# Attention scores from two fp32r parts in two 64-row tiles of the array, two heads at a time

## What was changed

`q` is split into two fp32r parts (HI, LO). The stack has three blocks of 16 rows, with the edge row and the two maximum rows 49 or 51 rows in all, so that the stacks of two neighbouring entries share one tile of 128 partitions, at rows 0 and 64. Exponent and maximum products therefore come from different halves of the rows. Two heads are scored at a time, at the even steps, and their four products of each kind are issued alternately; ScalarE and VectorE take both heads at the even step. Parts are stored with three DMAs and loaded with two (before: four and four), 4 bytes an element.

```diff
-STACK_LOADS = 5
+STACK_LOADS = 3
+STORES = 3
-MID, HI, LO = 0, 1, 2
-AT_MID, AT_HI, AT_LO, AT_LAST_HI, STORED = 0, 2, 5, 6, 7
+HI, LO = 0, 1
+AT_HI, AT_LO, AT_LAST_HI, STORED = 0, 2, 3, 4
-EDGE = 6 * DK
+EDGE = 3 * DK
+TILE_ROWS = P // 2
...
-        stack = [sb(f"stack{i}", [P, 2, NH, T], BF16) for i in range(RING)]
+        pair_stack = [sb(f"pair_stack{i}", [P, 2, NH, T], F32R) for i in range(RING // 2)]
...
+        def stack(r, start, stop):
+            return pair_stack[r // 2][r % 2 * TILE_ROWS + start:r % 2 * TILE_ROWS + stop, :, :, :]
...
-                store(MID, AT_MID, 2)
-                store(HI, AT_HI, 3)
+                store(HI, AT_HI, 2)
                 store(HI, AT_LAST_HI, 1)
...
-                sp.dma_start(stack[r][0:EDGE, KEY, :, :], parts[b, 0:EDGE, :]).then_inc(done, 16)
-                for at, first in ((0, AT_HI - 1), (2 * DK, AT_HI - 1), (4 * DK, AT_LO)):
-                    sp.dma_start(stack[r][at:at + 2 * DK, QUERY, :, :],
-                                 parts[b, first * DK:(first + 2) * DK, :]).then_inc(done, 16)
+                for side, first in ((KEY, AT_HI), (QUERY, AT_HI + 1)):
+                    sp.dma_start(stack(r, 0, EDGE)[:, side, :, :].bitcast(F32),
+                                 parts[b, first * DK:first * DK + EDGE, :]).then_inc(stack_loaded[r], 16)
...
+            def score_max(r, h, t):
+                rows = stack(r, 0, K_MASKED)
+                return nc.tensor.matmul(ps_max[h % 2][:, t * T:(t + 1) * T],
+                                        rows[:, QUERY, h, t * P:(t + 1) * P],
+                                        rows[:, KEY, h, :], start=True, stop=True)
...
# TensorE, the slot
                 for h in steps:
-                    score_exp(b, r, h)
-                    if ahead1:
-                        score_max(b1, r1, uses1, h)
+                    for scored in (h, h + 1) if h % 2 == 0 else ():
+                        exp_operands(b, scored)
+                        if ahead1:
+                            max_operands(b1, r1, uses1, scored)
+                        for t in range(TT):
+                            exp_score = score_exp(r, scored, t)
+                            if ahead1:
+                                max_score = score_max(r1, scored, t)
+                        exp_score.then_inc(exp_scored, 1)
+                        if ahead1:
+                            max_score.then_inc(max_scored, 1)
...
# ScalarE, the slot
-                    exps(b, h)
+                    for scored in (h, h + 1) if h % 2 == 0 else ():
+                        exps(b, scored)
...
# VectorE
-            def split_projection(b, i, stages=(0, 1, 2), bank=ps_up):
...
+            def split_projection(b, i, bank=ps_up):
+                dve.wait_ge(q_hi_done, b + 1)
+                nc.vector.tensor_tensor(q_parts[i][:, LO, :], bank[:, 0:T], q_parts[i][:, HI, :],
+                                        ALU.subtract).then_inc(q_lo_done, 1)
...
-                    if ahead1:
-                        maximum(b1, h)
-                    if ahead1 and h % HALF == HALF - 1:
+                    for scored in (h, h + 1) if h % 2 == 0 and ahead1 else ():
+                        maximum(b1, scored)
+                    if ahead1 and h % HALF == HALF - 2:
                         split_maxima(b1, h // HALF, 0)
```

More of the change, by code:

```diff
@@ L23 @@
 NEG = -1e30 / SCALE
-TWO_ONES = float(np.array([0x3F803F80], np.uint32).view(np.float32)[0])
 BLOCKS = 2 * T // 32
@@ L72, in attention_ffn @@
                   output_scale, out):
-    edges = nc.dram_tensor("edges_dram", (B + 2, 2, T), BF16, kind="Internal").ap()
-    parts = nc.dram_tensor("parts_dram", (B + 1, STORED * DK, NH * T), BF16, kind="Internal").ap()
+    edges = nc.dram_tensor("edges_dram", (B + 2, 2, T), F32, kind="Internal").ap()
+    masks_bf = nc.dram_tensor("masks_dram", (B + 2, T), BF16, kind="Internal").ap()
+    parts = nc.dram_tensor("parts_dram", (B + 1, STORED * DK, NH * T), F32, kind="Internal").ap()
     ctx = ExitStack()
@@ L102, in attention_ffn @@
         mask16 = sb("mask16", [B, T])
-        r16 = sb("r16", [B + 2, T], BF16)
-        neg16 = sb("neg16", [B + 2, T], BF16)
+        mask16_bf = sb("mask16_bf", [B + 2, T], BF16)
+        r16 = sb("r16", [B + 2, T], F32R)
+        neg16 = sb("neg16", [B + 2, T], F32R)
         x_masked = [sb(f"x_masked{i}", [P, T]) for i in range(2)]
         x_copy = [sb(f"x_copy{i}", [P, T]) for i in range(2)]
-        q_parts = [sb(f"q_parts{i}", [P, 3, T], BF16) for i in range(2)]
-        q_rest = sb("q_rest", [P, T])
-        stack = [sb(f"stack{i}", [P, 2, NH, T], BF16) for i in range(RING)]
+        q_parts = [sb(f"q_parts{i}", [P, 2, T], F32R) for i in range(2)]
+        pair_stack = [sb(f"pair_stack{i}", [P, 2, NH, T], F32R) for i in range(RING // 2)]
         v_ones = [sb(f"v_ones{i}", [P, TT, NH, 32]) for i in range(RING)]
@@ L112, in attention_ffn @@
         neg_max = sb("neg_max", [P, 2, 2, HALF * TT], BF16)
-        neg_max_rows = [sb(f"neg_max_rows{i}", [2 * HALF * TT, P], BF16) for i in range(2)]
+        neg_max_rows = [sb(f"neg_max_rows{i}", [2 * HALF * TT, P], F32R) for i in range(2)]
         probs = sb("probs", [P, NH, TT * T])
@@ L159, in attention_ffn @@
         scale_made = sem("scale_made")
-        q_rest_done, q_mid_done, q_lo_done = sem("q_rest_done"), sem("q_mid_done"), sem("q_lo_done")
+        q_lo_done = sem("q_lo_done")
         maxed, max_hi_done, max_split = sem("maxed"), sem("max_hi_done"), sem("max_split")
@@ L201, in store @@
                     to = parts[b, at * DK:(at + times) * DK, :].rearrange("(s d) (h t) -> (d h) s t", s=times, h=NH)
-                    part = q_parts[i][:, n:n + 1, :].broadcast_to([P, times, T])
+                    part = q_parts[i][:, n:n + 1, :].bitcast(F32).broadcast_to([P, times, T])
                     sp.dma_start(to, part).then_inc(parts_stored[i], 16)
                 sp.wait_ge(q_hi_done, b + 1)
-                sp.wait_ge(q_mid_done, b + 1)
-                store(MID, AT_MID, 2)
-                store(HI, AT_HI, 3)
+                store(HI, AT_HI, 2)
                 store(HI, AT_LAST_HI, 1)
@@ L216, in load_edge @@
                 row = bass.AP(row.tensor, row.offset, [*row.ap[:1], [0, NH], *row.ap[1:]])
-                sp.dma_start(stack[r][EDGE:K_MASKED, :, :, :], row).then_inc(stack_loaded[r], 16)
+                sp.dma_start(stack(r, EDGE, K_MASKED).bitcast(F32), row).then_inc(stack_loaded[r], 16)
             def load_stack(b, r):
-                done = stack_loaded[r]
-                sp.dma_start(stack[r][0:EDGE, KEY, :, :], parts[b, 0:EDGE, :]).then_inc(done, 16)
-                for at, first in ((0, AT_HI - 1), (2 * DK, AT_HI - 1), (4 * DK, AT_LO)):
-                    sp.dma_start(stack[r][at:at + 2 * DK, QUERY, :, :],
-                                 parts[b, first * DK:(first + 2) * DK, :]).then_inc(done, 16)
+                for side, first in ((KEY, AT_HI), (QUERY, AT_HI + 1)):
+                    sp.dma_start(stack(r, 0, EDGE)[:, side, :, :].bitcast(F32),
+                                 parts[b, first * DK:first * DK + EDGE, :]).then_inc(stack_loaded[r], 16)
             def load_maxima(b, r, half):
                 sp.wait_ge(max_copied, b * 2 + (half + 1))
-                sp.dma_start(stack[r][K_MASKED:K_ALL, QUERY, half * HALF:(half + 1) * HALF, :],
-                             neg_max_rows[half][:, :]).then_inc(max_loaded[half], 16)
+                sp.dma_start(stack(r, K_MASKED, K_ALL)[:, QUERY, half * HALF:(half + 1) * HALF, :].bitcast(F32),
+                             neg_max_rows[half][:, :].bitcast(F32)).then_inc(max_loaded[half], 16)
             def load_x(at, n, done):
@@ L238, in load_mask @@
                 sp.dma_start(mask_all[:, at:at + n, :],
-                             edges[at:at + n, R_ROW, :].partition_broadcast(P)).then_inc(done, 16)
+                             masks_bf[at:at + n, :].partition_broadcast(P)).then_inc(done, 16)
             def first():
@@ L250, in first @@
                 for row, rows in ((R_ROW, r16), (NEG_ROW, neg16)):
-                    sp.dma_start(edges[:, row, :], rows[:, :]).then_inc(mask_stored, 16)
-                sp.wait_ge(mask_stored, 2 * 16)
+                    sp.dma_start(edges[:, row, :], rows[:, :].bitcast(F32)).then_inc(mask_stored, 16)
+                sp.dma_start(masks_bf[:, :], mask16_bf[:, :]).then_inc(mask_stored, 16)
+                sp.wait_ge(mask_stored, 3 * 16)
                 load_mask(2, 6, x_second)
-                sp.wait_ge(constants_set, RING)
+                sp.wait_ge(constants_set, RING // 2)
                 store_parts(0, 0)
@@ L259, in first @@
                     load_edge(r, r)
-                sp.wait_ge(parts_stored[0], 64)
+                sp.wait_ge(parts_stored[0], STORES * 16)
                 load_stack(0, 0)
-                sp.wait_ge(parts_stored[1], 64)
+                sp.wait_ge(parts_stored[1], STORES * 16)
                 load_stack(1, 1)
```

(49 more changed lines are left out.)

## What the kernel has to compute

```python
q = xt @ Wq.T                                   # (B, T, D), split into 8 heads of 16
scores = scale * einsum('bhqd,bhkd->bhqk', qh, qh)
logits = (scores * cmask + (1.0 - cmask) * NEG) * rmask      # one mask, by query and by key
attn = softmax(logits)
out = (attn @ qh) @ Wo.T
hidden = relu((out @ sign(up).T) * up_scale)                # 1024 hidden
y = x + (hidden @ sign(down).T) * down_scale * output_scale
```

## The kernel as it stood

| | before |
|---|---|
| median of 3 runs | 233.93 us |
| the profiled execution, its own time | 235.46 us |
| its span in the profile | 233.8 us |
| PE busy | 196.9 us (84%) |
| DVE busy | 168.7 us (72%) |
| ACT busy | 137.9 us (59%) |
| POOL busy | 71.8 us (31%) |
| DMA moved | 28.66 MB in 28500 packets |
| granted TensorE clock, mean | 0.985 |
| 0 to 20 us | PE busy 5.29 us, DMA share 0.66 |
| 20 to 60 us | PE busy 31.45 us, DMA share 0.75 |

### Its profile

One profiled execution on the slowest core, in us unless ns is written; L12 is line 12 of the kernel. 1 busy time (PEld: TensorE's weight loads), 2 busy tenths in 40 slices (PEclk: granted clock), 3 DMA queues, 4 the chain that ended last, 5 costly groups with the idle time before them and its releaser, 6 DMA issues.

```text
span 233.8 us, 5527 instructions
## 1 busy us (share of the span) xinstructions
PE 196.9 (84%) x1734; PEld 148.3 (63%) x1734; DVE 168.7 (72%) x354; ACT 137.9 (59%) x311; POOL 71.8 (31%) x86
## 2 busy tenths in 40 slices
PE   0621898957699999999799979997999799999884
PEld 0500254634478877887588758875887588777774
DVE  7721865886637798779877987798779977843572
ACT  2200155946559478946794679476856785688050
POOL 4240001000344047405540474036412741245050
PEclk9999999988979999999999999999999999999999
DMA  5669564698715254526252535254525452010011
GB/s 140 208 170 219 133 185 125 192 301 250 188 39 140 79 140 126 142 80 181 79 137 79 147 114 137 79 137 123 137 79 137 123 137 79 1 48 0 3 45 46
DMA packets 28500, 28.66 MB, mean 123 GB/s; under 512 B 3410, under 2 KB 24582, under 8 KB 28486
## 3 DMA queue, kind: packets, MB, share of 16 engines
q1 hardware_dynamic: 27926, 26.66, 43.1%
q0 software_dynamic: 560, 1.84, 2.2%
HBM read 18.44 MB, written 9.91 MB: 121 GB/s over the span
## 4 chain that ended last, share of the span: by engine, by line
PE 59%; DVE 16%; DMA 10%; SPq 6%; issue 4%; ACT 4%; ACTq 0%; DVEq 0%
PE ps_ctx L450 12%; PE ps_down L476 11%; PE ps_exp L431 10%; PE ps_max L419 9%; DMA stack<-parts_dram 5%; DVE maxima L703 5%; PE ps_up L466 4%; PE ps_down L466 3%; DVE q_parts L695 3%; PE ps_up L399 2%; PE ps_turn L408 2%; SPq L203 2%; PE ps_turn L458 2%; DMA down_raw<-in_down_t 2%; DMA parts_dram<-q_parts 2%
## 5 line engine op out<-in xcount | busy, mean ns | idle before, releaser
L703 DVE TENSOR_REDUCE maxima<-ps_max 128x2 f32<-128x512 f32 x128 | 85.8, 682 | 37.0 <-PE ps_max L419 35.7
L613 ACT ACTIVATE probs<-ps_exp 128x512 f32<-128x512 f32 x128 | 75.6, 600 | 35.8 <-PE ps_exp L431 32.7
L419 PE MATMUL ps_max<-stack 97*128 97x256 bf16 x256 | 52.7, 290 | 11.5 <-DMA stack<-parts_dram 8.0
L431 PE MATMUL ps_exp<-stack 99*128 99x256 bf16 x256 | 52.0, 286 | 7.0 <-DMA stack<-neg_max_rows 4.4
L353 POOL TENSOR_TENSOR hid_lo<-hidden,hid_hi 128x512 fp32r<-128x512 f32 x29 | 37.0, 1277 | 37.3 <-ACT hid_hi L628 36.9
L419 PEld LDWEIGHTS ps_max<-stack 97*128 97x128 bf16 x256 | 25.0, 103 | 20.6 <-issue 9.8
L450 PE MATMUL ps_ctx<-probs,v_ones 128*32 128x256 f32 x512 | 36.6, 405 | 0.0
L431 PEld LDWEIGHTS ps_exp<-stack 99*128 99x128 bf16 x256 | 17.7, 100 | 24.0 <-issue 16.8
L476 PE MATMUL ps_down<-down_sign,hid_hi 128*128 128x256 f32 x112 | 30.9, 307 | 0.0
L476 PE MATMUL ps_down<-down_sign,hid_lo 128*128 128x256 f32 x112 | 28.1, 282 | 0.0
L360 POOL TENSOR_TENSOR out_all<-out_all,x_all (+1 forms) x7 | 8.9, 1271 | 59.1 <-DVE out_all L753 59.1
(11 more groups left out here) (70 smaller groups left out, 292.9 us busy)
## 6 DMA issues: line engine op xcount, KB each, us to landing
stack<-parts_dram SPq DMA_DIRECT2D x16, 384.0 KB
stack<-parts_dram SPq DMA_DIRECT2D x48, 128.0 KB
parts_dram<-q_parts SPq DMA_DIRECT2D x17, 192.0 KB, 2.1
parts_dram<-q_parts SPq DMA_DIRECT2D x17, 128.0 KB, 1.9
parts_dram<-q_parts SPq DMA_DIRECT2D x34, 64.0 KB, 1.8
out<-out_all POOLq DMA_DIRECT2D x7, 256.0 KB, 2.6
up_raw<-in_up_t SPq DMA_DIRECT2D x2, 512.0 KB, 3.4
down_raw<-in_down_t SPq DMA_DIRECT2D x2, 512.0 KB, 4.0
```

What stands on the lines that cost most here:

```text
L419: mm = nc.tensor.matmul(ps_max[h % 2][:, t * T:(t + 1) * T], stack[r][0:K_MASKED, QUERY, h, t * P:(t + 1) * P], stack[r][0:K_MASKED, KEY, ...
L431: mm = nc.tensor.matmul(ps_exp[h % 2][:, t * T:(t + 1) * T], stack[r][0:K_ALL, KEY, h, t * P:(t + 1) * P], stack[r][0:K_ALL, QUERY, h, :], ...
L613: nc.scalar.activation(probs[:, h, :], ps_exp[h % 2][:, :], ACT.Exp, scale=SCALE).then_inc(exp_done, 1)
L703: nc.vector.reduce_max(maxima[:, h // HALF, h % HALF, :], ps_max[h % 2][:, :].rearrange("p (t k) -> p t k", t=TT), AX_X).then_inc(maxed, 1)
```

## A guess before measuring

TensorE was taken as the bound, busy 22.50 of 24 us. A saving of 1.3 us over some 13 batches (17 us), plus 3 at the start, less about 4 for bursts, gave 16 us: 218 us, range 207 to 233.

## Timing with the edit

The kernel now needs 4.0% more time.

The changed kernel takes 243.78 us (median of 4 runs, 241.92 to 246.81), the kernel before 234.05 us beside it. The ratio is 1.040, 95% interval 1.031 to 1.050: slower by about 4%, outside the range that was given. The profiled execution is the slowest of the four (246.81 us) and counts as one in the slower of the two states of an execution, so its waits and its lower clock are somewhat worse than in a typical run (the other three took 241.92 to 243.84 us).

A forecast was written before the change was run, and what follows sets the result against it.

The forecast's parts named there:

- transfers of unchanged size: First 60 us: they wait for transfers of unchanged size; shorter splitting and fewer stores and loads should save about 3 us there.
- The term for the start: First 60 us: shorter splitting, three stores for four and two stack loads for four save about 3 us.
- The term for the overlap: Score matmuls on TensorE: exponent and maximum matmuls in different row halves overlap, 3.6 us a batch becoming about 2.0, 1.6 saved.
- The rival of slow weight loads: TensorE: 191 ns fp32r weight loads of both halves pass one after another, no overlap, about 229 us; no separate chance given.
- The rival for a slower kernel: No overlap, and bursts make TensorE wait about 0.7 us more a batch for free banks: 239 us; slower overall 0.14.
- The term for bursts: Scoring two heads in one burst needs both banks of each kind free: a loss of about 4 us.
- The term for VectorE: VectorE loses a 0.94 us cast and a subtraction of about 0.5 a batch, drops to about 8.7, doesn't become the bound.

## Afterwards

### Why the prediction was wrong

**The cause of the loss.** An entry's stack, the operands of its score matmuls, is loaded from DRAM. It filled 96 of the 128 partitions before; it now fills 48 rows within one half of them, and its loads became slow. 4096-byte packets over 96 rows took 214 ns, the 8192-byte packets into 48 rows take 866 ns; from first packet to last the 768 KB of an entry took 3.7 us and now take 5.1. With half of these bytes sent to the other 64 rows the kernel took 226.97 us, with them sent to a spare tile in the same 64 rows 237.70 us, at equal bytes, packets and waits. So where the bytes land is worth 10.7 us: it turns a gain of 3% over the kernel before into a loss of nearly 2%. Whether the half counts, or only that 48 different rows are reached in place of 96, no run separates. Cutting each load in two, with everything landing where it did, brought the changed kernel to 238.33 us (ratio 1.021 for 1.040), so uncut loads are worth about 2% more; why wasn't separated.

The Trainium skill, in "SBUF — State Buffer", section "Door 1: The DMA port swizzle", says that DMA bandwidth goes by how many of 16 ports the partitions reach, that rows 0 to 63 reach eight of them, rows 64 to 127 the other eight, and that rows 32 apart share one. By its figure of about 27 GB/s a port, and its map, which puts eight of 48 rows on the busiest port, an estimate for the two loads is 2 x 8 x 8192 bytes / 27 GB/s = 4.9 us, and half of that with the bytes spread over both halves as in the run with the other 64 rows. The traces agree with the first, 4.7 us with all bytes in the same rows and 5.1 in the changed kernel. They don't agree with the second: spread loads took 4.0 us and not 2.4, so this estimate misses whatever else bounds them, and no run shows what that is. No run here maps the single ports.

**Where it hurts.** The failed step of the prediction is its phrase "transfers of unchanged size": it priced the loads by bytes and by their number, never asked into which partitions they go, and had no term for them at all in the steady part. The size is unchanged (384 KB twice an entry), the time isn't. In the kernel before the loads weren't in the steady part of the chain of waits. After it they are its first item, and one pair of loads lands 7.3 us after its issue. From 84 to 204 us TensorE itself waits 4.7 us for them, once 1.51 us at 121.77 us, and 3.0 us more for the small transfers of the maximum rows, issued on the same queue as the loads. After that wait of 1.51 us it runs at the lower level of the clock, 0.21 us a matmul for 0.12. But the loss doesn't need the clock: with half of the bytes in a spare tile in the same 64 rows the granted clock was 1.00 from 84 to 204 us, as with them in the other 64, and the kernel was still 10.7 us slower.

**The term for the start** had the wrong sign. The forecast was 3 us saved in the first 60 us by shorter splitting and fewer DMAs. But the first exponent of the fifth entry starts at 83.8 us for 77.6, so 6.2 of the 11.3 us between the two profiled executions are lost there, before the steady part. With the bytes spread it starts at 77.6 us, as in the kernel before, so even then nothing was saved.

**The term for the overlap** was right as a mechanism and far too large. It was 1.6 us an entry from half as many steps. The halves do run side by side, in steps of 0.12 us with the two starts 0.01 us apart. But a burst, the eight score matmuls of two heads, counted from its neighbours, takes 1.12 us for 1.14 in bfloat16 where feed-forward matmuls follow and 0.88 for 1.11 where the context product does. That is 0.02 to 0.23 us a burst, with four bursts 0.1 to 0.9 us an entry, and the pace of the kernels free of the slow loads agrees: 11.0 us an entry for 11.2 with bfloat16 pairs. What was left out is the price of entering and leaving the 64-row matmuls: the step into a burst, the first within it and the step out of it take 0.21 to 0.22 us instead of some 0.12. The step after that takes 0.23, but 0.20 in the bfloat16 kernel as well. The Trainium skill says in "TensorEngine Tiling (Array Packing)", section "Key Properties", that changing the tiling mode drains the TensorE. The trace fits, with about 0.1 us at each of three steps; that these are the drain was not tested.

**The rival of slow weight loads** (fp32r loads of 191 ns that pass one after another) didn't happen: both halves load their weights at once, two loads of 0.18 us starting 0.01 us apart. Its 229 us also left out the 4 us that the forecast charged for bursts.

**The rival for a slower kernel,** 239 us by TensorE waiting for free banks, comes near the measured time by luck. The changed kernel's waits on TensorE are for transfers.

**The term for bursts** had the wrong sign as well. It charged 4 us for scoring two heads at once. With the order alone changed, in bfloat16, the kernel took 228.91 us, 5.3 less than before; with the order alone undone in the changed kernel it took 248.46 us, 4.7 more. In the kernel before TensorE waited, from 84 to 204 us, 3.5 us for the negative maxima and 1.9 us for VectorE to free a bank; with pairs of heads in bfloat16 both waits are gone, and TensorE is busy for 23.9 of 24 us where it was for 22.5. Scoring pairs was the one part of the change that clearly paid.

**The term for VectorE** came out near: 1.4 us an entry less was forecast, its busy time fell from 168.7 to 152.7 us, 1.0 an entry, and it didn't become the bound.

**The steps between the runs:** from 234.2 us, the order of the scores takes off 5.3 (228.91). Overlap, shorter splitting and loads spread over both halves take off 1.9 more (226.97), which isn't clear of the noise, as the intervals of the two ratios overlap (0.971, 0.964 to 0.978, and 0.978, 0.972 to 0.984). Loads into the same 64 rows add 10.7 (237.70), and uncut loads 5 to 6 (243.78). The steps add up because each starts where the last one ended; the sum is no further proof.

### What to carry to other kernels

A load has three sizes: bytes, packets, and the partitions that it reaches. Before a tile is squeezed into fewer rows, look in the chain of waits at how much slack its loads have; here the same bytes took 5.1 us in place of 3.7, and that was enough. Row tiling of the array paid here by the length of a run of tiled matmuls between two changes of shape, not by the count of matmuls halved; and an order that hands two units of work at once to the readers is cheap to try by itself.

### What the runs showed of the hardware

- The same 4096-byte packets took 260 ns when half of the bytes went to the other 64 rows and 385 ns when all went to the same ones, at equal bytes and packets. The loads of an entry took 4.0 and 4.7 us from first packet to last.
- Matmuls for the other half of the rows overtake. Issued as four for one half, then four for the other, they started in pairs 0.01 to 0.02 us apart, and the kernel took 228.33 us for 226.97 with the alternate order. The Trainium skill says in "TensorE: Matmul & The Clock Gate", section "The mechanism", that matmuls start strictly in program order; this trace shows otherwise, and the measurement decides.
- Weight loads of the two halves overlap too, with starts 0.01 us apart. Around a burst of 64-row matmuls between 128-row ones, three steps cost about 0.1 us more than a step among like matmuls.
